# A seventh buffer slot for the input planes, and loads issued between the stores, in a wavelet convolution kernel

### What is the reference?

```python
def haar2d(x):                       # 2x2 blocks -> ll, lh, hl, hh, each at half size
    ...
def dwconv(x, w):                    # 5x5, SAME, one filter per channel
    ...
def conv(x, base_w, base_b, base_scale, wconv_w, wscale):
    cur, level_coeffs = x, []
    for i in range(3):
        co = haar2d(cur)
        cur = co[:, :, 0]
        flat = dwconv(co.reshape(B, C * 4, h, w), wconv_w[i]) * wscale[i]
        level_coeffs.append(flat.reshape(B, C, 4, h, w))
    next_ll = 0
    for i in reversed(range(3)):
        co = level_coeffs[i].at[:, :, 0].add(next_ll)
        next_ll = ihaar2d(co)
    return dwconv(x, base_w) * base_scale + base_b + next_ll

x = x + conv(group_norm(x, 32 groups of 3 channels), ...)
```

### Which lines change?

`X` gets a seventh slot. The slot that channel `ch + 5` is loaded into was then last used by channel `ch - 2`, and the stores are counted in two sets of semaphores, for even and odd channels. The loads stand between the stores, with the fourth behind a wait for unit 3 of `ch`. To make room, `EA` now lies over `XH` and `XL`, so their pads are cleared, and they are first written, after the level-0 table has been stored; `EB` moves to the last three slots, and four channels instead of three are loaded ahead of the table stores.

```diff
-    SLOTS = 6
+    SLOTS = 7
...
-        XH = sb("XH", [128, 2, 4 * NG, MCOL], f16)
-        XL = sb("XL", [128, 2, 4 * NG, MCOL], f16)
+        XHL = sb("XHL", [128, 2, 2, 4 * NG, MCOL], f16)
+        XH, XL = XHL[:, 0, :, :, :], XHL[:, 1, :, :, :]
...
-        EA = sb("EA", [C, 32 * PX], f16)
...
-        EB = X[0:C, 3:6, :].rearrange("p s n -> p (s n)").bitcast(f16)[:, 0:32 * PXE]
+
+        EA = XHL[0:C, :, :, :, :].rearrange("p a b n m -> p (a b n m)")[:, 0:32 * PX]
+        EB = X[0:C, SLOTS - 3:SLOTS, :].rearrange("p s n -> p (s n)").bitcast(f16)[:, 0:32 * PXE]
...
-        stored = [sem(f"stored{q}") for q in range(PARTS)]
+
+        stored = [[sem(f"stored{q}{n}") for q in range(PARTS)] for n in range(2)]
...
-                wait(sp, stored[q], (ch - SLOTS + 1) * 16)
+                before = ch - SLOTS
+                wait(sp, stored[before % 2][q], (before // 2 + 1) * 16)
...
-                sp.dma_start(plane(out, place, q), X[0:P, s, q * PART:(q + 1) * PART]).then_inc(stored[q], 16)
+                sp.dma_start(plane(out, place, q), X[0:P, s, q * PART:(q + 1) * PART]).then_inc(stored[ch % 2][q], 16)
...
-            for ch in range(GC):
+            for ch in range(SLOTS - 3):
                 for q in range(PARTS):
                     load_part(ch, q, x_place(ch))
...
-            sp.wait_ge(pads_clear, 12)
+            sp.wait_ge(pads_clear, 8)
...
-            for ch in range(GC, SLOTS):
+            for ch in range(SLOTS - 3, 6):
                 for q in range(PARTS):
                     load_part(ch, q, x_place(ch))
...
-                out_place = x_place(ch - 1) if store else 0
-                in_place = x_place(ch + 5) if load else 0
-                for q in range(PARTS + 1):
-                    if store and q < PARTS:
-                        store_part(ch - 1, q, out_place)
+                for q in range(PARTS):
+                    if store:
+                        store_part(ch - 1, q, x_place(ch - 1))
                     if load and q > 0:
-                        load_part(ch + 5, q - 1, in_place)
+                        load_part(ch + 5, q - 1, x_place(ch + 5))
+                if load:
+
+                    wait(sp, o_done, at(UNITS, ch, 4))
+                    load_part(ch + 5, PARTS - 1, x_place(ch + 5))
...
-            for t in (XH, XL):
-                for m0, m1 in ((0, SHIFT), (SHIFT + P, MCOL)):
-                    nc.scalar.memzero(t[:, :, :, m0:m1].rearrange("p b n m -> p (b n) m")).then_inc(pads_clear, 1)
...
             for n in range(3):
                 normalise(0, n)
+
+            act.wait_ge(table_first[0], 16)
+            act.wait_ge(table_in[0], 16)
+            for t in (XH, XL):
+                for m0, m1 in ((0, SHIFT), (SHIFT + P, MCOL)):
+                    nc.scalar.memzero(t[:, :, :, m0:m1].rearrange("p b n m -> p (b n) m")).then_inc(pads_clear, 1)
             act.wait_ge(pads_clear, 12)
```

More of the change, by code:

```diff
@@ L263, in _ @@
             for q in range(PARTS):
-                sp.wait_ge(stored[q], C * 16)
+                for n in range(2):
+                    sp.wait_ge(stored[n][q], (C // 2) * 16)
         @block.gpsimd
```

### What did one profiled run look like?

One profiled execution on the slowest core, in us unless ns is written; L12 is line 12 of the kernel. 1 busy time (PEld: TensorE's weight loads), 2 busy tenths in 40 slices (PEclk: granted clock), 3 DMA queues, 4 the chain that ended last, 5 costly groups with the idle time before them and its releaser, 6 DMA issues.

```text
span 1987.0 us, 92763 instructions
## 1 busy us (share of the span) xinstructions
PE 1816.6 (91%) x41696; PEld 1655.8 (83%) x41696; DVE 1469.0 (74%) x2814; ACT 957.6 (48%) x1490; POOL 964.6 (49%) x964
## 2 busy tenths in 40 slices
PE   0489999999999999999999999999999999999996
PEld 0388888888888888888888888888888888888886
DVE  7387777778777877777777777787877787777763
ACT  4245454544545454545454545545454545454542
POOL 0045454645455554545454545454554545454546
PEclk9999999999999999999999999999999999999998
DMA  8756666666666666666666666666666666666633
GB/s 232 203 150 177 195 180 191 183 198 184 193 186 187 197 178 189 185 200 174 197 179 193 182 194 179 200 186 186 194 183 188 186 199 179 187 179 202 180 110 102
DMA packets 148216, 365.92 MB, mean 184 GB/s; under 512 B 24656, under 2 KB 61520, under 8 KB 147536
## 3 DMA queue, kind: packets, MB, share of 16 engines
q1 hardware_dynamic: 147824, 360.00, 63.2%
HBM read 194.56 MB, written 165.35 MB: 181 GB/s over the span
## 4 chain that ended last, share of the span: by engine, by line
issue 51%; POOL 49%; POOLq 0%
POOL X L286 39%; POOL N L273 10%; POOLq L156 0%; POOLq L49 0%; POOLq L273 0%; POOLq L848 0%
## 5 line engine op out<-in xcount | busy, mean ns | idle before, releaser
L622 PE MATMUL O<-TW,XH 64*128 64x96 f16 (+3 forms) x16128 | 1070.6, 217 | 29.2 <-DMA TW<-table 19.3
L622 PEld LDWEIGHTS O<-TW,XH 64*128 64x128 f16 (+1 forms) x16128 | 781.6, 95 | 111.3 <-issue 72.7
L622 PE MATMUL O<-TW,XL 64*128 64x96 f16 (+3 forms) x8064 | 825.9, 216 | 2.7 <-issue 2.6
L286 POOL TENSOR_TENSOR X<-X,N 112x448 f32<-112x448 f32 x768 | 769.5, 1042 | 7.5
L273 POOL TENSOR_TENSOR N<-N 112x448 f32<-112x448 f32 x192 | 194.9, 1037 | 1010.3 <-ACT N L353 1010.3
L520 DVE SCALAR_TENSOR_TENSOR X<-O,X 112x896 f32<-112x896 f32 (+2 forms) x480 | 478.4, 997 | 71.8 <-PE O L622 68.2
L316 ACT ACTIVATE XH<-S 128x448 f16<-128x448 f32 x672 | 334.9, 542 | 386.8 <-PE S L615 312.6
L622 PEld LDWEIGHTS O<-TW,XL 64*128 64x128 f16 (+1 forms) x8064 | 517.1, 96 | 2.5 <-issue 2.3
L497 DVE TENSOR_TENSOR XL<-S,XH 128x448 f16<-128x448 f32 x672 | 394.8, 619 | 94.0 <-ACT XH L316 91.3
L456 DVE BATCH_NORM_STATS2 ST<-X 112x6 f32<-112x448 f32 x768 | 437.2, 613 | 1.4 <-DMA X<-in_x 1.2
L615 PE MATMUL S<-ident,XN 112*128 112x112 f32 x2688 | 339.2, 265 | 77.0 <-DVE XL L504 58.8
(11 more groups left out here) (56 smaller groups left out, 452.3 us busy)
## 6 DMA issues: line engine op xcount, KB each, us to landing
X<-in_x SPq DMA_DIRECT2D x384, 392.0 KB
out<-X SPq DMA_DIRECT2D x384, 392.0 KB
TW<-table SPq DMA_DIRECT2D x384, 72.0 KB, 2.4
TW<-table SPq DMA_DIRECT2D x384, 30.0 KB, 3.2
table<-X SPq DMA_DIRECT2D x2, 3360.0 KB, 26.0
table<-EA SPq DMA_DIRECT2D x1, 2400.0 KB, 36.9
table<-X SPq DMA_DIRECT2D x2, 672.0 KB, 13.3
table<-EA SPq DMA_DIRECT2D x1, 480.0 KB, 26.2
```

What stands on the lines that cost most here:

```text
L286: op = nc.gpsimd.tensor_tensor(v[:, :, a, :, :], v[:, :, a, :, :], n, ALU.add)
L622: op = nc.tensor.matmul(bank, lhs, rhs, start=not begun[0], stop=True, skip_group_check=True)
```

### How long did it take before?

| what | before |
|---|---|
| median of 3 runs | 1995.1 us (1986.3 to 2005.47) |
| profiled execution: its time, its span | 1988.81 us, 1987.0 us |
| TensorE matmul busy | 1816.6 us, 91% |
| VectorE busy | 1469.0 us, 74% |
| ScalarE, GpSimd busy | 957.6 us, 964.6 us |
| granted TensorE clock, mean | 0.995 |
| share of 16 DMA engines taken by the queue | 63.2% |
| the queue, loads of X waiting for a store's landing | 548.1 us in 324 waits |
| the queue, stores waiting for GpSimd's sum | 195.7 us in 197 waits |
| one load or store of a quarter plane | 392.0 KB |
| table stores of level 0, issue to landing | 36.9 us (2400 KB part) |

### What did the forecast say?

The prediction took TensorE to bound the steady part, with 0 us per channel from the change, and added 7 us at the start: 1995 + 7 = 2002 us, stated as 2001 us since part may be hidden, range 1988 to 2014 us.

### Did it help?

Change in run time: +2.3%.

The changed kernel took 2044.43 us (median; 2035.27 to 2058.31) beside 1999.96 us before: 1.0233 times, 95% interval 1.0201 to 1.0265. It is slower by some 44 us.

What follows compares the result with a forecast made beforehand.

Steps and rivals of the forecast that it cites:

- a load's wait for a store's landing: Store-and-load queue, steady part: the 548 us of waits for landings lie off the path; 0 us per channel expected.
- TensorE waits for DMA only where a row says so: TensorE before the change: it waited for its weight table twice, 19.3 us in all, 18.0 us of it at the start.
- the clock would stay full: Steady part, 1100 to 1500 us: TensorE is busy 385.00 of 400 us at full clock and bounds the kernel.
- a fourth channel ahead of the table stores: Start: four more loads, 1.6 MB at 217 GB/s, delay everything behind them on the queue by 7 us.
- clearing the pads behind the level-0 table: Start: pads take 2 us, channel 0 is ready at about 79 to 80 us, ahead of weight tables at 85 us.
- The way to a slower end: Start: level-0 table lands 15 us later, TensorE starts near 95 us, 2012 us; slower by over 1% had chance 0.09.
- bunched loads: Steady part, added to the late level-0 table: 0.1 us per channel, giving 2021 us, past 1% slower.

### Why was the prediction wrong?

The prediction was 2001 us, within 1% of before, with a range up to 2014; the kernel measured 2044.43 us. The main cause is that the loads of X, no longer held by the landing of a store, go out back to back with the stores, and TensorE's instruction blocks then arrive late. In the profiled pair TensorE's gaps that no semaphore explains grew from 20.5 to 69.5 us; each of the long ones ends just behind the landing of a 16 KB packet of instructions, and always at the same place in TensorE's count of 256 instructions. With the landing waits put back, and the seventh slot and the rest of the change kept, the kernel took 2010.74 us, 1.0015 times before (0.9999 to 1.003) instead of 1.0233, and these gaps fell to 35.3 us.

Point by point:

- **That a load's wait for a store's landing is off the path, so taking it away costs or gives 0 us per channel.** This is the step that failed. The wait was read rightly as one whose data nobody missed: before the change VectorE waited 1.2 us in all for X, and after the change no wait for X is left among its rows. But it also paced the queue, and that second effect is in no row of waits. Less the 9.8 us at the start, the median's 44 us are 35 us in 96 channels, 0.36 us each, of gaps and of lost clock.
- **That TensorE waits for DMA only where a row says so.** Its weight-table waits did stay small (19.3 and 11.3 us, nearly all at the start). The DMA that hurt was the one without a semaphore: each of the 36 gaps over 0.7 us ended 1.2 to 1.7 us after a 16 KB packet of the instruction queue had landed.
- **That the clock would stay full.** The prediction took TensorE's work as fixed. Nine spells of 3.4 us at half clock, each at the end of a gap of 1.7 us or more, cost 15 us in the profiled execution; TensorE was busy 17.1 us longer at the same instruction count.
- **That a fourth channel ahead of the table stores shifts the start by 7 us.** Right in mechanism, a little small: TensorE began at 87.98 instead of 78.17 us, 9.8 us. With three channels ahead it began at 80.42 us, but that kernel took 2046.26 us, so the runs do not show the shift in the time.
- **That clearing the pads behind the level-0 table hides behind the weight tables.** Right: the pads began at 67.06 us (69 predicted), channel 0 was converted at 77.9 us (79 to 80 predicted), and TensorE waited on for the tables until 87.98 us (85 predicted).
- **The way to a slower end** was a late level-0 table, with bunched loads at 0.1 us per channel as an extra (2021 us). The extra was the real cause, at over three times its price, and the table was not late.

What the runs rule out: the slot and the shared memory (2010.74 us with both kept), the moved weight-table loads as the main cause (2041.36 us with them back inside the channel's period), and the need for a landing wait as such: with no landing wait, but the four loads held behind four points of TensorE's progress, all after the last store, it took 2001.53 us, 0.9972 times before (0.9952 to 0.9993).

What stays open: how the backlog, the bytes of issued transfers that are not yet moved, delays a block. An instruction packet took the same once it had started (0.99 us before, 1.01 us after, middle of 331), so the delay lies ahead of its start, and the moment at which a block is asked for is not in the trace. By the Trainium skill's page "DMA: Bandwidth & Descriptors", section "Queues, rings and completion order", a DMA engine takes turns between queues, one packet (there a group of descriptors) at a time; no run here shows whose turn was waited for. Holding all stores back for a single burst gave 2046.58 us and 39.2 us of long gaps instead of 55.9, though the backlog was over 0.8 MB for 34% of the time instead of 24%, so a law from backlog to time is not shown. Nor is it shown why spreading the loads ended below the kernel before in spite of its later start; the trace of before is of a run of 1988.81 us, 11 us under the median, and other runs may hold more gaps.

### What carries over to other kernels?

A wait in the DMA queue that holds up nobody's data may still be the brake that keeps bulk transfers apart; when it goes, put another pace in its place, such as the compute engine's own progress, and keep the transfers apart over the period. In a long unrolled program look at "issue" gaps in the middle of a run of like matmuls and at the instruction queue's packets beside them, before and after any change of transfer timing. Gaps of about two microseconds there cost their own length, and nine of the 36 here cost 1.7 us more by the clock.

### What did the runs show of the hardware?

- 41,696 matmuls with as many weight loads need a new 16 KB block every 5.8 us in the kernel before, over the DMA engines that carry the data, and a block landed only 2.6 us (middle case) ahead of its first instruction. TensorE went on 1.4 us after a late block had landed.
- Nine times in the changed kernel the granted clock fell to half for 3.4 us, beginning between 0.1 us before and 1.4 us after the moment at which TensorE resumed behind a gap of 1.7 to 2.9 us; other gaps of like length passed without a fall, such as the one of 2.4 us shown above.
- The issue of a store grew from 0.9 to 2.4 us within one burst of eight transfers of 392 KB, while the issues of the loads between them stayed at 0.8 to 0.9 us. In that kernel the middle issue of a store took 1.7 us when the backlog was over 1 MB and 0.9 us when it was under 0.2 MB; the backlog stayed under 1.5 MB.
